# Second layer of seven experts in f32r products of high and low parts, the last one by slots

## The edit

In experts 1 to 7 the hidden values (`hid`) and the second layer's weights (`w2_s`) are each split into an f32r high part and an f32r low part. Experts 1 to 6 multiply the high weights by the high and low hidden values side by side (372 columns, two results beside one another in a bank) and the low weights by the high hidden values (186 columns); ScalarE copies the second result out of PSUM and VectorE adds the two and the bias. The transposes of the next expert's rows stand ahead of the last two of the eight blocks of the first half. Expert 7 has the slots on the output partitions (96 and 90) and 256 weight columns moving, three products for each block and slot tile; VectorE scales each slot tile and adds a bias that was scaled beforehand, so the last transposes and ScalarE's scaling go. Expert 0 stays in float32. `hid`, `buf_t`, `out_t` and a new `out_low` lie where the first patches were (`first_t`), and the split weights share their buffers with the split patches.

```diff
-        tok_h, tok_l = (sb(n, [128, KP, D], f32r) for n in ("tok_h", "tok_l"))
-        patch_h, patch_l = (sb(n, [128, KP, FIRST], f32r) for n in ("patch_h", "patch_l"))
+        split = [sb(f"split{i}", [128, KF * D], f32r) for i in range(4)]
...
+        w2_h, w2_l = ([wide(split[i][:, :], KF) for i in pair] for pair in ((0, 2), (1, 3)))
...
+        hid_hl = sb("hid_hl", [128, KF, 2, SL], f32r)
@@ SyncE
+            for n in range(len(GROUPS)):
+                drained(sp, "a", n)
+            sp.dma_start(last_b2, b2_rows).then_inc(last_b2_in, 16)
@@ ScalarE
+            def split_w2_high(e, q):
+                act.wait_ge(w2_in[q], 8 * (e - q) + 16)
+                for pair in range(PAIRS):
+                    f = slice(2 * pair, 2 * pair + 2)
+                    copy(w2_h[q][:, f], w2_s[q][:, f]).then_inc(w2_high, 1)
+            def read_low(e):
+                for k in range(KD):
+                    act.wait_ge(down_done, e * KD + k + 1)
+                    copy(out_low[:, k], bank(DOWN_BANKS[k])[:, SL:2 * SL]).then_inc(low_read, 1)
...
+            split_w2_high(1, 1)
             with act.Fori(0, NE // 2 - 1) as i:
                 for j in range(2):
                     e = 2 * i + 1 + j
...
                     for pair in range(1, PAIRS):
                         hidden(e, 1 - j, pair)
+                    split_w2_high(e + 1, j)
+                    read_low(e)
...
-            act.wait_ge(coef_ready, NE)
-            act.wait_ge(out_free, NE - 1)
-            for s, size in enumerate(SIZES):
-                act.wait_ge(out_turned, NE + s)
-                act.activation(out_s[1][0:size, s, :], bank(LAST_BANKS[s])[0:size, 0:D], ACT.Copy,
-                               scale=coef_cur[1][0:size, s:s + 1]).then_inc(out_s_ready, 1)
@@ VectorE
+            def split_hidden(e):
+                for pair in range(PAIRS):
+                    f = slice(2 * pair, 2 * pair + 2)
+                    dve.wait_ge(hid_ready, e * PAIRS + pair + 1)
+                    dve.tensor_copy(hid_hl[:, f, 0], hid[:, f]).then_inc(hid_high, 1)
+                    dve.wait_ge(hid_high, (e - 1) * PAIRS + pair + 1)
+                    dve.tensor_tensor(hid_hl[:, f, 1], hid[:, f], hid_hl[:, f, 0], ALU.subtract).then_inc(hid_split, 1)
+            def split_w2_low(e, q, pairs):
+                for pair in pairs:
+                    f = slice(2 * pair, 2 * pair + 2)
+                    dve.wait_ge(w2_high, (e - 1) * PAIRS + pair + 1)
+                    dve.tensor_tensor(w2_l[q][:, f], w2_s[q][:, f], w2_h[q][:, f], ALU.subtract).then_inc(w2_split, 1)
+            def read_both(e, q):
+                for k in range(KD):
+                    dve.wait_ge(low_read, (e - 1) * KD + k + 1)
+                    ins = dve.scalar_tensor_tensor(out_t[:, k, :], bank(DOWN_BANKS[k])[:, 0:SL], b2_cur[q][:, k:k + 1],
+                                                   out_low[:, k], ALU.add, ALU.add)
+                ins.then_inc(out_t_ready, 1)
...
             with dve.Fori(0, NE // 2 - 1) as i:
                 for j in range(2):
                     e = 2 * i + 1 + j
+                    split_hidden(e)
+                    split_w2_low(e + 1, j, range(0, 2))
                     take_in(e + 1, j)
+                    split_w2_low(e + 1, j, range(2, PAIRS))
                     dve.wait_ge(out_s_ready, e)
...
-                    read_out(e, 1 - j)
+                    read_both(e, 1 - j)
...
+            for s, size in enumerate(SIZES):
+                dve.wait_ge(down_done, (NE - 1) * KD + s + 1)
+                dve.scalar_tensor_tensor(out_s[1][0:size, s, :], bank(DOWN_BANKS[s])[0:size, 0:D], last_coef(s, size),
+                                         last_bias[0:size, s], ALU.mult, ALU.add).then_inc(out_s_ready, 1)
@@ TensorE
+            def down_split(e, q, d, blocks):
+                dst = bank(DOWN_BANKS[d])
+                if blocks[0] == 0:
+                    pe.wait_ge(out_t_ready, e)
+                for f in blocks:
+                    if d == 0 and f % 2 == 0:
+                        pe.wait_ge(hid_split, (e - 1) * PAIRS + f // 2 + 1)
+                    cols = slice(d * 128, (d + 1) * 128)
+                    pe.matmul(dst[:, 0:2 * SL], w2_h[q][:, f, cols], hid_hl[:, f].rearrange("p a s -> p (a s)"),
+                              start=f == 0, stop=False)
+                    ins = pe.matmul(dst[:, 0:SL], w2_l[q][:, f, cols], hid_hl[:, f, 0], start=False, stop=f == KF - 1)
+                if blocks[-1] == KF - 1:
+                    ins.then_inc(down_done, 1)
+            def down_rows(e, q, s):
+                dst = bank(DOWN_BANKS[s])[0:SIZES[s], 0:D]
...
+                for f in range(KF):
+                    high, low = (hid_hl[:, f, i, s * ST:s * ST + SIZES[s]] for i in range(2))
...
+                    pe.matmul(dst, high, w2_h[q][:, f, :], start=f == 0, stop=False)
+                    pe.matmul(dst, high, w2_l[q][:, f, :], start=False, stop=False)
...
+                    ins = pe.matmul(dst, low, w2_h[q][:, f, :], start=False, stop=f == KF - 1)
+                ins.then_inc(down_done, 1)
@@ expert(), after its first layer
-                down(e, q, 0, range(KF), not first)
-                if not last:
-                    turn_in(e + 1, 1 - q)
...
+                pe.wait_ge(w2_split, e * PAIRS)
                 if last:
                     for s in range(SLOT_TILES):
-                        turn_last(s)
+                        down_rows(e, q, s)
+                    return
+                down_split(e, q, 0, range(KF - 2))
+                turn_in(e + 1, 1 - q)
+                down_split(e, q, 0, range(KF - 2, KF))
+                down_split(e, q, 1, range(KF))
```

More of the change, by code:

```diff
@@ L89, in blocks, with vit_block @@
     return a.reshape(-1, 128, a.shape[-1]).transpose(1, 0, 2).reshape(128, -1)
-def vit_block(nc, first, patches, const, vectors, attn, w1, w2, xrows, out):
+def vit_block(nc, first, patches, const, vectors, attn, w1, w2, b2_rows, xrows, out):
     f32r = mybir.dt.float32r
@@ L139, in vit_block @@
         patch_t = sb("patch_t", [128, KP * (B * NP2 - FIRST)])
-        tok_h, tok_l = (sb(n, [128, KP, D], f32r) for n in ("tok_h", "tok_l"))
-        patch_h, patch_l = (sb(n, [128, KP, FIRST], f32r) for n in ("patch_h", "patch_l"))
+        split = [sb(f"split{i}", [128, KF * D], f32r) for i in range(4)]
+        tok_h, tok_l = (wide(t[:, 0:KP * D], KP) for t in split[:2])
+        patch_h, patch_l = (wide(t[:, 0:KP * FIRST], KP) for t in split[2:])
+        w2_h, w2_l = ([wide(split[i][:, :], KF) for i in pair] for pair in ((0, 2), (1, 3)))
         h_t = sb("h_t", [128, KD, N])
@@ L154, in vit_block, with held @@
         rows_in = [sb(f"rows_in{q}", [ST, SLOT_TILES, D]) for q in range(2)]
-        buf_t = [sb(f"buf_t{q}", [128, KD, SL]) for q in range(2)]
-        hid = sb("hid", [128, KF, SL])
-        out_t = sb("out_t", [128, KD, SL])
+        def held(i, k):
+            return first_t[:, :, :].rearrange("p k d -> p (k d)")[:, i * SL:(i + k) * SL].rearrange("p (k s) -> p k s", k=k)
+        hid, buf_t = held(0, KF), [held(KF, KD), held(KF + KD, KD)]
+        hid_hl = sb("hid_hl", [128, KF, 2, SL], f32r)
+        out_t, out_low = held(KF + 2 * KD, KD), held(KF + 3 * KD, KD)
         out_s = [sb(f"out_s{q}", [ST, SLOT_TILES, D]) for q in range(2)]
@@ L213, in vit_block @@
         idle = sb("idle", [1, 1])
+        last_b2 = z_s[0:ST, 0:D]
+        last_bias = wide(z_s[0:ST, D:D + SLOT_TILES * D], SLOT_TILES)
         ps = ctx.enter_context(nc.psum_tensor("ps", [128, 8 * 512], f32))
@@ L222, in vit_block @@
         DOWN_BANKS = (4, 7)
-        LAST_BANKS = (6, 5)
         const_in, attn_in, vec_in = sem("const_in"), sem("attn_in"), sem("vec_in")
@@ L259, in vit_block @@
         slots_known = sem("slots_known")
+        w2_high, w2_split = sem("w2_high"), sem("w2_split")
+        hid_high, hid_split, low_read = sem("hid_high"), sem("hid_split"), sem("low_read")
         prepared = sem("prepared")
+        last_b2_in = sem("last_b2_in")
         A, B_, C, E = range(len(GROUPS))
@@ L915, in _ @@
             read_out(0, 0)
+            split_w2_low(1, 1, range(PAIRS))
             with dve.Fori(0, NE // 2 - 1) as i:
@@ L922, in _, with last_coef @@
                                     ).then_inc(coef_ready, 1)
-                    read_out(e, 1 - j)
[L925 to L931, removed]
-            for s, size in enumerate(SIZES):
-                last_half(KD - 1, slice(s * ST, s * ST + size)).then_inc(out_t_ready, 1)
+                    read_both(e, 1 - j)
+            def last_coef(s, size):
+                c = (NE - 1) * SLOT_TILES + s
+                return coef[0:size, c:c + 1]
+            split_hidden(NE - 1)
+            dve.wait_ge(last_b2_in, 16)
+            for s, size in enumerate(SIZES):
+                ins = dve.tensor_scalar(last_bias[0:size, s], last_b2[0:size, :], last_coef(s, size), None, ALU.mult)
+            step(ins)
+            dve.wait_ge(out_free, NE - 1)
```

(39 more changed lines are left out.)

## The computation

```python
n = b * t                                    # 32 * 37 = 1184
gates = softmax(xf @ w_router + b_router)
topv, topi = jax.lax.top_k(gates, 2)
cap = max(1, int(1.25 * n / e))              # 185
buf = zeros((e, cap, d)).at[e_flat, posc].add(where(keep, xf[tok], 0))
h = gelu(einsum('ecd,edf->ecf', buf, w1) + b1[:, None, :], approximate=False)
out = einsum('ecf,efd->ecd', h, w2) + b2[:, None, :]
y = zeros((n, d)).at[tok].add(w[:, None] * out[e_flat, posc])
y = y / ws                                   # ws: the sum of a token's kept gates
```

## The kernel as it stood

| quantity | before |
|---|---|
| median time | 174.18 us |
| profiled execution, its own time | 173.59 us |
| span of its profile | 171.8 us |
| TensorE busy (products) | 158.7 us, 92% |
| VectorE busy | 68.6 us, 40% |
| ScalarE busy | 60.4 us, 35% |
| GpSimd busy | 49.8 us, 29% |

### One profiled run, no edit

How to read it: one execution, slowest core, us unless ns; L and a number is a source line. 1 busy time by engine, 2 the same in 40 slices (tenths; PEclk the granted TensorE clock), 3 DMA queues, 4 the chain that set the end, 5 groups by cost and what they waited for, 6 DMA issues and landing times.

```text
span 171.8 us, 2880 instructions
## 1 busy us (share of the span) xinstructions
PE 158.7 (92%) x1029; PEld 148.6 (87%) x1029; DVE 68.6 (40%) x276; ACT 60.4 (35%) x148; POOL 49.8 (29%) x51
## 2 busy tenths in 40 slices
PE   7899999999999699989899999999999999999910
PEld 7479999986885699889799999999999999999900
DVE  0085873597689995978420301102002020030010
ACT  4116552426445039433035062250521605306010
POOL 2005322044040000004408338074370642406041
PEclk9999999999999858999999999999999999999995
DMA  5999920093031502500488877789767897502213
GB/s 186 409 408 423 382 79 0 20 384 130 4 106 53 159 6 70 161 18 27 95 293 199 300 248 164 224 219 296 241 147 228 235 279 237 83 0 27 23 8 37
DMA packets 17151, 28.37 MB, mean 165 GB/s; under 512 B 1273, under 2 KB 13763, under 8 KB 17013
## 3 DMA queue, kind: packets, MB, share of 16 engines
q1 hardware_dynamic: 14677, 25.38, 43.7%
q0 software_dynamic: 2464, 2.86, 9.7%
HBM read 24.10 MB, written 4.14 MB: 164 GB/s over the span
## 4 chain that ended last, share of the span: by engine, by line
PE 73%; DVE 14%; DMA 6%; issue 2%; POOL 2%; POOLq 1%; SPq 0%; ACT 0%; ACTq 0%; DVEq 0%
PE ps L1128 22%; PE ps L1118 21%; PE ps L1024 6%; PE ps L978 6%; PE ps L1039 4%; DMA first_t<-first 4%; PE ps L959 3%; DVE prod L755 2%; DVE z_s L753 2%; PE ps L1136 2%; DMA rows_in<-xrows,src_row 2%; DVE onehot L730 2%; PE ps L1106 1%; DVE at_p L895 1%; PE ps L943 1%
## 5 line engine op out<-in xcount | busy, mean ns | idle before, releaser
L584 ACT ACTIVATE hid<-ps,b_cur 128x186 f32<-128x186 f32 x64 | 23.1, 412 | 57.9 <-PE ps L1118 57.9
L463 POOL DMA_INDIRECT out_rows<-out_s,dst_row x16 | 23.7, 1483 | 47.8 <-ACT out_s L595 39.4
L868 DVE COPY buf_t<-ps 128x372 f32<-128x372 f32 (+1 forms) x8 | 4.2, 520 | 47.7 <-PE ps L1106 47.6
L448 POOL DMA_INDIRECT rows_in<-xrows,src_row x14 | 13.9, 991 | 32.0 <-DVE src_row L846 28.0
L1118 PE MATMUL ps<-buf_t,w_even 128*128 128x186 f32 x128 | 21.7, 321 | 0.7 <-DVE buf_t L868 0.7
L1128 PE MATMUL ps<-hid,w_even 128*128 128x186 f32 x128 | 21.7, 321 | 0.0
L1118 PE MATMUL ps<-buf_t,patch_t 128*128 128x186 f32 x128 | 21.5, 320 | 0.0
L1128 PE MATMUL ps<-hid,patch_t 128*128 128x186 f32 x128 | 21.5, 321 | 0.0
L1118 PEld LDWEIGHTS ps<-buf_t,w_even 128*128 128x128 f32 x128 | 20.2, 190 | 1.0 <-issue 1.0
L1128 PEld LDWEIGHTS ps<-hid,patch_t 128*128 128x128 f32 x128 | 20.3, 190 | 0.0
L1128 PEld LDWEIGHTS ps<-hid,w_even 128*128 128x128 f32 x128 | 20.3, 190 | 0.0
(11 more groups left out here) (159 smaller groups left out, 223.1 us busy)
## 6 DMA issues: line engine op xcount, KB each, us to landing
w_even<-w SPq DMA_DIRECT2D x8, 1024.0 KB, 5.5
patch_t<-w SPq DMA_DIRECT2D x8, 1024.0 KB, 5.3
patch_t<-patches SPq DMA_DIRECT2D x2, 972.0 KB, 12.0
att<-attn SPq DMA_DIRECT2D x1, 1280.0 KB, 9.2
first_t<-first SPq DMA_DIRECT2D x1, 870.0 KB, 6.8
xrows<-xn SPq DMA_DIRECT2D x3, 288.0 KB, 2.4
out_rows<-h SPq DMA_DIRECT2D x3, 288.0 KB
first_t<-first SPq DMA_DIRECT2D x1, 580.0 KB, 4.1
```

Source lines behind the costliest of these rows:

```text
L448: pool.indirect_dma_start(out=rows_in[q][0:SIZES[s], s, :], out_offset=None, in_=xrows[:, :], in_offset=bass.IndirectOffsetOnAxis(ap=src_r ...
L463: pool.indirect_dma_start(out=out[:, :], out_offset=bass.IndirectOffsetOnAxis(ap=dst_row[0:SIZES[s], c:c + 1], axis=0), in_=out_s[q][0:SIZ ...
L584: ins = act.activation(hid[:, f, :], bank(pair)[:, (f % 2) * SL:(f % 2 + 1) * SL], ACT.Gelu, bias=b1_cur[q][:, f:f + 1])
```

## Measured

Run time went down by 3.0%.

| quantity | before | changed |
|---|---|---|
| median time | 174.48 us (172.84 to 174.79) | 169.18 us (167.75 to 169.35) |
| profiled execution, its own time | 173.59 us | 169.34 us |
| span of its profile | 171.8 us | 167.5 us |
| from TensorE's last product to the end of the span | 8.4 us | 5.7 us |
| VectorE busy | 68.6 us, 40% | 111.4 us, 67% |

The ratio is 0.9703, 95% interval 0.9653 to 0.9753: faster by 3%, inside the forecast range. By the two profiled executions alone the gain is 4.3 us; executions of one kernel lie up to 2 us apart (the ranges in the table).

A forecast was written before the change was run, and what follows sets the result against it. The prediction took TensorE to bound the kernel before the change, and VectorE's loop each changed period. From 174.2 us it took 3.9 for six experts and 2.0 for the last expert and end: 168.3 us, range 165.0 to 172.4.

The forecast's parts named there:

- The pair of f32r products at 258 ns: Second layer, experts 1 to 6: 168 ns for 372 columns plus 90 for 186, making 1.0 us less per expert on TensorE.
- VectorE's loop of 10.0 to 10.6 us as the limit of a period: Experts 1 to 6: VectorE's work after the last GELU outlasts TensorE's 9.9 us, keeping about 0.65 us per expert, 3.9 us.
- The single durations: New work per expert: copying 512 columns takes ScalarE some 0.66 us, subtracting as many takes VectorE 0.68 us.
- The end of the kernel: Last expert: products 5.7 us, 0.6 more; from TensorE's last product to the last scatter's issue 2.3 us, not 4.9; net 2.0 less.
- The forecast's way to a slower kernel: Experts 1 to 6: 186 f32r columns cost 316 ns, a pair 484, losing 2.7 us each: 188 us; slower by over 1%: 0.25.

## Looking back

### Why the prediction was right in its time, and where a step of it failed

The forecast was 168.3 us and the measured time is 169.18 us, a gain of 5.3 us from 174.48. It has two sources. The larger is TensorE's work: six experts run their second layer in f32r products, 4.51 us instead of 5.09, and their period falls from 10.91 to 10.36 us, 3.3 us in all, and TensorE is busy all through a period before and after. With float32 products put back in them, and every split still made, the period was 10.91 us again. The last expert's slot form is the other: it adds 0.6 us of products, but only 5.7 instead of 8.4 us pass from TensorE's last product to the end, 2.1 us net. With only that form undone the layer fell from 5.69 to 4.81 us while the end grew to 8.8 us, a loss of 2.2 us. The two sources make 5.4 us in the profiles.

**The pair of f32r products at 258 ns: the term that was too small.** The prediction added 13 ns of overhead, seen on 324-column products, to each product's columns, and got 168 + 90 ns for 372 and 186 columns. The pair takes 282 ns; the term that was too small is the 90 ns, and the narrow product takes about 112. Behind 186 columns, 78 ns at 2.4 GHz, the next product's 128 weight columns cannot be loaded in time. This was shown from both sides: with 64 instead of 128 weight columns in the wide product, all moving columns alike, a pair fell to 257 ns, the forecast's 258, and a weight load's record from 188 to 134 ns; with three 186-column products for each pair, every product took 112 ns. That kernel was no faster than the one before the change (173.85 us, ratio 1.0005). The Trainium skill, "TensorE: Matmul & The Clock Gate", section "LDWEIGHTS (loading the stationary operand)", puts a load, in ns, at the number of weight columns over 1.2, an estimate of 107 ns for 128 columns: the 112 ns of a stream of narrow products agree, and so does the fall with 64 columns. In the Trainium skill the same page ("TensorE: Matmul & The Clock Gate"), section "Weight-path perf modes — Fast Weight Load (FWL) and DoubleRow", leaves float32 weights out of the fast load; the trace lists these f32r weights as f32, and their 112 ns fit.

**VectorE's loop of 10.0 to 10.6 us as the limit of a period: this step failed.** The prediction let a period be set by a loop: after an expert's last GELU VectorE splits, subtracts and copies, and only then reads the output that TensorE's next transposes await. It set 9.9 us of TensorE against this loop and took about 0.65 us of gain per expert from the loop. The loop is real but shorter: with the 186-column products left out, so that TensorE had about 8.5 us of work, the period stopped at 9.93 us. TensorE's own work is 10.36 us, so TensorE remains the limit, busy in all of the 10.36 us while VectorE is busy for 7.5. That the gain per expert, 0.55 us, came near the forecast is partly luck: one term was too small and the other too large. The single durations were right (512 columns: 0.63 us on ScalarE and 0.69 on VectorE against 0.66 and 0.68), but their records overlap where one follows another: four such copies on ScalarE took 2.19 us against 2.6 forecast.

**The end of the kernel: right.** For the last expert's slot form 5.7 us of products were forecast, and 2.3 us from TensorE's end to the end of the last scatter's issue; measured were 5.69 us and 2.25 us (161.81 to 164.06).

**The forecast's way to a slower kernel, narrow f32r products at the float32 rate: this did not happen.** The 186-column product costs 112 to 115 ns, not 316.

**A part that was not priced.** The transposes of the next expert's gathered rows now stand ahead of the last two of eight blocks of products, and so cover VectorE's last split of the hidden values. With them back between the two halves of the layer the period was 10.72 us instead of 10.36, 2.2 us over six experts.

What stays open: the changed kernel's profiled execution lost 1.1 us in the routing, where the granted clock stayed at its lower level to about 68 us instead of 66 and 24 products took 6.99 us instead of 5.78. The profiled executions of six kernels that differ from it only in the experts did not lose it, and what brings it about in some executions was not tried. The rest of the spread of 1.6 us between executions of the changed kernel has no cause shown.

### What to carry to other kernels

Count a product as the longer of its moving columns and the load of the next product's weights: here an f32r product of 186 columns costs 112 ns for 78 ns of columns, and one of 372 columns some 13 ns more than its 155. So high and low parts that stand side by side as 372 moving columns gained 3.3 us over six experts, where three narrow products lost 1.7 us. Put work whose operands are already there, such as the transposes of gathered rows, where TensorE would wait for the last operands of a layer. At the end of a kernel a form with more products can pay, if its results leave without transposes and the first half is stored during the second.

### What the runs showed of the hardware that was not expected

- One f32r product of 128 x 128 weights with 186 moving columns took 112 ns in a stream, and with 372 columns about 170 ns (282 - 112); products of 128 x 96 and 128 x 90 weights with 256 columns took 118 ns each. By the 78, 155 and 107 ns of their columns, only the first lies far above.
- The record of a load of 128 weight columns lasts 188 ns and that of 64 columns 134 ns, while in a stream one load starts 112 ns after another: a load's record is longer than what it costs the stream.
- VectorE's busy time of 7.5 us and ScalarE's of 5.7 us in each period left TensorE's float32 products beside them as they were: 10.91 us a period.
- A 1 MB weight load landed in 5.1 to 5.9 us by the medians of the profiles; in two profiles ScalarE waited 0.6 and 1.2 us for one of them, and the experts took 0.2 and 0.5 us longer for it.
